# Reordering GpSimd's weight sums and row additions in batch 0, and the weave of the second product

### What is the reference?

```python
h = _layer_norm(x, ln_mlp_scale, ln_mlp_offset)
h = jax.nn.gelu(h @ w_fc1 + b_fc1, approximate=False) @ w_fc2 + b_fc2
return x + h
```

### What does the change do?

In batch 0 `weight_sums` is issued ahead of `rstd_mlp`, `affine_mlp` and `terms_lo` of the same block (in batch 1 as well). Sets of sums get their halves two blocks after they are made, so four sets are finished in batch 0 and the fifth in pair 0 of batch 1. Batch 0's four `add_crow_mlp` go from blocks 12 to 15 to blocks 7, 13 and 15 (two). In `fc1_pair` rows 2 and 3 of the first `fc2` come singly after B21 and B22 in place of after T1, and the second `fc2` is split around T4.

```diff
@@ -39,8 +39,8 @@
 NE = 14
 PRODUCTS, SUMS = 7, 7
 SUM_STEPS = (2, 5, 8, 11, 14, 17, 20, 23)
-SUMS_AHEAD = 5
-SUM_PAIRS = (1, 3, 4)
+SUMS_AHEAD = 4
+SUM_PAIRS = (0, 1, 3, 4)
 (E_B11, E_B21, E_B22, E_T1, E_T2, E_T3, E_T4) = range(0, NE, 2)
 M_LOOKS = 6
 
@@ -639,6 +639,8 @@
                 g.tensor_scalar(gh[:, n % 2, 0], g32[:, n % 2], up[:, UP_G:UP_G + 1], 1.0,
                                 ALU.mult, ALU.mult).then_inc(s_ghi, 1)
                 e = row_step(b, f)
+                if n in SUM_STEPS:
+                    weight_sums(SUM_STEPS.index(n))
                 if b + 1 < B:
                     if e in (1, 2):
                         rstd_mlp(k + e - 1)
@@ -652,10 +654,17 @@
                         terms_lo(2 * b + e // 12, True)
                     if e in (7, 13):
                         terms_lo(2 * b + e // 13, False)
-                if n in SUM_STEPS:
-                    weight_sums(SUM_STEPS.index(n))
-                if f >= 12:
-                    add_crow_mlp(TPB * b + f - 12)
+                if b:
+                    if f >= 12:
+                        add_crow_mlp(TPB * b + f - 12)
+                else:
+                    if f == 7:
+                        add_crow_mlp(0)
+                    if f == 13:
+                        add_crow_mlp(1)
+                    if f == 15:
+                        add_crow_mlp(2)
+                        add_crow_mlp(3)
 
         @block.scalar
         def _(act):
@@ -812,8 +821,8 @@
                         w_hi(k)
                 if n in (6, 12):
                     terms_hi(n // 12)
-                if n % 3 == 0 and n:
-                    sums_hi(n // 3 - 1)
+                if n >= 2 and n - 2 in SUM_STEPS:
+                    sums_hi(SUM_STEPS.index(n - 2))
             for b in range(1, B):
                 for i in range(NF):
                     k = NF * (b - 1) + i
@@ -1266,8 +1275,8 @@
                 for k in late_blocks(f):
                     w_lo(k)
                 rows_step(0, f)
-                if f % 3 == 0 and f:
-                    sums_lo(f // 3 - 1)
+                if f >= 2 and f - 2 in SUM_STEPS:
+                    sums_lo(SUM_STEPS.index(f - 2))
             dve.wait_ge(s_xlo, ATT)
             for b in range(1, B):
                 for i in range(NF):
@@ -1471,22 +1480,27 @@
                 else:
                     pe.wait_ge(s_gelu, FC)
                 product(b, kvp[1], s2, E_T2)
-                fc2(n - 2 if k else n - 1, (0, 1))
-                if k == 0:
+                if k:
+                    fc2(n - 2, (0, 1))
+                else:
+                    fc2(n - 1, (0, 1))
                     pe.wait_ge(s_xr, ATT)
                 product(b, acc[0], s1, E_T1)
-                fc2(n - 2 if k else n - 1, (2, 3))
                 pe.wait_ge(s_p1, k + 1)
                 product(b, kvp[0], a12, E_B21)
+                fc2(n - 2 if k else n - 1, (2,))
                 pe.wait_ge(s_comb, SUMS * k + 1)
                 product(b, kvp[1], s4, E_B22)
+                fc2(n - 2 if k else n - 1, (3,))
                 if k:
                     pe.wait_ge(s_comb, SUMS * k)
                 product(b, acc[1], s3, E_T3)
                 if k:
-                    fc2(n - 1)
+                    fc2(n - 1, (0, 1))
                 pe.wait_ge(s_comb, SUMS * k + 6)
                 product(b, acc[1], a22, E_T4)
+                if k:
+                    fc2(n - 1, (2, 3))
 
             def fc2(n, rows=range(TPB)):
                 b, r = divmod(n, FC)
```

### What did one profiled run look like?

How to read it: one execution, slowest core, us unless ns; L and a number is a source line. 1 busy time by engine, 2 the same in 40 slices (tenths; PEclk the granted TensorE clock), 3 DMA queues, 4 the chain that set the end, 5 groups by cost and what they waited for, 6 DMA issues and landing times.

```text
span 924.6 us, 13394 instructions
## 1 busy us (share of the span) xinstructions
PE 898.8 (97%) x4617; PEld 520.2 (56%) x4617; DVE 699.3 (76%) x1201; ACT 404.8 (44%) x1044; POOL 421.2 (46%) x432
## 2 busy tenths in 40 slices
PE   8999999999999999999999999988999999999998
PEld 6888534444445888833444444433456666666664
DVE  5988888887766898878888886675768857766445
ACT  2473475555553166266565565435313221221211
POOL 0581115464431680111656763285857754552113
PEclk9999999999999999999999999999999999999999
DMA  9945323456867515401444576703041221211001
GB/s 331 343 133 175 99 62 91 81 87 129 194 167 187 206 57 192 116 12 35 79 82 95 104 179 169 241 26 83 23 109 47 40 41 46 40 37 51 1 1 46
DMA packets 159048, 97.98 MB, mean 106 GB/s; under 512 B 129922, under 2 KB 130562, under 8 KB 157956
## 3 DMA queue, kind: packets, MB, share of 16 engines
q1 hardware_dynamic: 158404, 96.50, 39.8%
q10 hardware_dynamic: 576, 0.62, 0.2%
HBM read 61.18 MB, written 4.19 MB: 71 GB/s over the span
## 4 chain that ended last, share of the span: by engine, by line
PE 72%; issue 8%; DVE 8%; POOL 7%; ACT 2%; DMA 2%; SPq 0%; DVEq 0%; POOLq 0%
PE pair L1405 14%; PE acc L1427 14%; PE pair L1504 13%; PE kvp L1339 10%; PE kvp L1449 6%; PE pair L1361 5%; PE acc L1449 4%; PE kvp L1441 2%; DVE qk_bias L1245 2%; POOL x L568 2%; PE acc L1351 1%; ACT ls L743 1%; POOL qk_bias L639 1%; DVE mx L855 1%; PE kvp L1382 1%
## 5 line engine op out<-in xcount | busy, mean ns | idle before, releaser
L1504 PE MATMUL pair<-mreg,qk_bias 128*128 128x512 f16 x768 | 181.9, 381 | 12.1 <-DVE qk_bias L1245 11.6
L1405 PE MATMUL pair<-mreg,hT 128*128 128x512 f16 x768 | 171.6, 379 | 2.7 <-DMA hT<-xs 2.7
L1405 PEld LDWEIGHTS pair<-mreg,hT 128*128 128x128 f16 x768 | 74.6, 98 | 96.6 <-issue 4.4
L1504 PEld LDWEIGHTS pair<-mreg,qk_bias 128*128 128x128 f16 x768 | 74.5, 98 | 91.6 <-DVE qk_bias L1245 15.7
L743 ACT ACTIVATE ls<-ls,ntop 128x64 f32<-128x64 f32 x512 | 125.2, 333 | 0.0
L717 ACT ACTIVATE qk_bias<-qk_bias,vec,dn_f 128x512 f32<-128x512 f32 x48 | 39.1, 814 | 177.1 <-DVE qk_bias L1023 177.1
L1427 PE MATMUL acc<-vreg,pt_hi 128*128 128x512 f16 x512 | 115.7, 379 | 0.7 <-DMA pt_hi<-ph 0.7
L639 POOL TENSOR_SCALAR qk_bias<-qk_bias,up 128x512 f16<-128x512 f32 x64 | 49.5, 773 | 124.8 <-ACT qk_bias L717 123.6
L1245 DVE SCALAR_TENSOR_TENSOR qk_bias<-qk_bias,up 128x512 f16<-128x512 f32 x64 | 73.0, 1141 | 40.2 <-POOL qk_bias L639 39.2
L578 POOL TENSOR_TENSOR ls<-ls,tot 128x1024 f32<-128x1024 f32 x32 | 61.2, 1913 | 74.6 <-DVE tot L1066 74.6
L1427 PEld LDWEIGHTS acc<-vreg,pt_hi 128*128 128x128 f16 x512 | 50.0, 98 | 61.3 <-DMA pt_hi<-ph 1.4
(11 more groups left out here) (173 smaller groups left out, 1515.8 us busy)
## 6 DMA issues: line engine op xcount, KB each, us to landing
vreg<-weights_dram SPq DMA_DIRECT2D x48, 512.0 KB, 5.4
ls<-w_dram SPq DMA_DIRECT2D x48, 256.0 KB, 2.9
mreg<-weights_dram SPq DMA_DIRECT2D x15, 512.0 KB, 5.9
x<-x_dram SPq DMA_DIRECT2D x4, 1024.0 KB, 5.9
vreg<-w_dram SPq DMA_DIRECT2D x4, 1024.0 KB, 5.5
mreg<-w_dram SPq DMA_DIRECT2D x4, 1024.0 KB, 7.4
y_dram<-x SPq DMA_DIRECT2D x16, 256.0 KB, 2.0
qk_bias<-rows_dram SPq DMA_DIRECT2D x2, 256.0 KB, 6.0
```

Source lines behind the costliest of these rows:

```text
L1405: last = t_.matmul(pairs[slot][:, grp * BLK:(grp + 1) * BLK], hT[:, slot, half * C + c, :], m16[:, grp * GH:(grp + 1) * GH, b, c, mhalf, : ...
L1504: last = t_.matmul(pairs[q // 2][:, (q % 2) * BLK:(q % 2 + 1) * BLK], gh[:, n % 2, half, q * P:(q + 1) * P], w[:, whalf], start=(r == 0 an ...
```

### How long did it take before?

| | |
|---|---|
| median of 3 runs | 926.77 us |
| profiled execution, its own time | 926.42 us |
| its span | 924.6 us |
| TensorE busy | 898.8 us (97%) |
| VectorE busy | 699.3 us (76%) |
| GpSimd busy | 421.2 us (46%) |
| ScalarE busy | 404.8 us (44%) |
| TensorE's waits for L1245 from 590 us on | 11.6 us in 9 waits, the longest 3.6 us |
| MLP, batch 0 | 581.5 to 678.4 us of the span |
| MLP, batches 1 to 3 | 678.4 us to the end |

### What happened to the run time?

The edit hardly moved the run time (-0.31%).

The changed kernel takes 924.2 us (median of 20 runs, 922.51 to 926.4), the kernel before in the same sessions 926.94 (925.23 to 929.46): ratio 0.9969, 95% interval 0.9961 to 0.9978, so 2.7 us or 0.3% faster. I had forecast 920.0 us.

The account below looks back on a forecast made before the run. TensorE, busy 97% of the span, was taken to bound the kernel, so only its waits can be won. Terms 2.5 + 1.8 + 1.5 + 1.3 + 1.1 - 1.0 = 7.2 us gave 919.6, stated as 920.0 us, range 916.5 to 924.0.

Parts of the forecast that it names:

- With the sums first they fill that idle time: After blocks 2 and 8 of batch 0, four sums (2.9 us) would fill GpSimd's 3.54 us idle wait for VectorE's statistics.
- Blocks 2 to 6: Batch 0: win the 2.25 us wait after block 2 and the 0.75 us trailing it, give back 0.5: 2.5 us.
- Blocks 7 and 8: Batch 0: the sums' 2.9 us come off after block 8, a 1.26 us row addition enters block 7: net 1.8 us.
- The slow matmuls: Twelve matmuls after batch 0's longest wait take 4.26 us against 2.76; with the wait gone, 1.5 us should go.
- Block 12's row addition: Block 12 of batch 0 loses its row addition, winning 1.3 us of a 1.76 us wait.
- The last pair: The last pair's product comes 1.3 us earlier, covering the 1.06 us wait before the last second product: 1.1 us won.
- Pair 0 of batch 1: The low half of one set of sums, 1.27 us, moves ahead of output tiles TensorE waits for: 1.0 us lost.
- The weave gives nothing in pairs that never wait: The second product's quarters, woven more finely, give nothing in pairs where TensorE never waits.
- The feared 0.5 us in every pair: VectorE's two additions come 0.5 us late in each of 24 pairs, ending near 932 us; slower had 0.04.

### Why was the prediction wrong in size?

The prediction was that TensorE bounds the kernel and only its waits can be won; that holds. It gave the right direction, 7 us of gain to 920.0 us, and a range of 916.5 to 924.0; the kernel took 924.2 us, a gain of 2.7 us. In what follows, batch 0 is the stage from the first second product (`fc2`) to the first product of batch 1, and the rest what comes after it; the scaling is GpSimd's operation that makes the high half of GELU's output, and the root is the one it takes for batch 1's layer norm from VectorE's statistics. A wait "at block 8" is TensorE's wait ahead of the second product of that block.

**Main cause.** The gain comes from GpSimd's sums of weights going ahead of the root: that part alone takes 922.93 us (ratio 0.9959; the whole change has 0.9969, and the intervals overlap), and its two stages are 3.5 us shorter than those of the kernel before, 2.2 of it in batch 0. The terms of the prediction for this part (2.5, 2.9 and 1.5 us, all in batch 0) come to 6.9 us. The sums do not fill idle time for free. They now run beside VectorE's halves and normalisation, and both engines slow each other: four sums take 4.1 us in place of 2.9, VectorE's operations 1.13 to 1.21 us in place of 0.75, so the statistics that the root needs come 1.7 us later (5.19 us after the scaling in place of 3.45). With block 8's sums cut to one column, which leaves nearly all of their work out, the operations were back at 0.75 us and the statistics at 3.46 us, and TensorE's waits at blocks 8 and 9 were 0.72 and 0.73 us where the full sums in the same order left 1.10 and 2.08. The Trainium skill says on its page SBUF — State Buffer, in the section "SBUF: two separate sides", that VectorE's operations with two inputs in SBUF and GpSimd's operations that read SBUF take turns on a shared pair of ports: whichever starts first holds it for its whole instruction. The trace agrees in kind: while both run, from the second sum on, an instruction of either engine starts 1.05 to 1.24 us after the one ahead, a little less than the sum of the two alone (0.68 and 0.66 us from start to start). That the slowing comes from both engines running at once is shown by the cut sums; that it is the ports is the page's account, which no run here tests.

The failed step is "With the sums first they fill that idle time", the time in which GpSimd waits for the statistics, and with it the terms that I took from it, those of blocks 2 to 6 and of blocks 7 and 8 and the slow matmuls. Term by term:

- *Blocks 2 to 6, 2.5 us.* I took the whole wait of 2.25 us at block 3 and the 0.75 us at block 4. With the sums ahead and nothing else changed the first went from 2.25 to 1.14 us, 1.1 us, and the second stayed. It went only where the low half of the first set of sums left block 3 too, so in the changed kernel this term is 1.9 us.
- *Blocks 7 and 8, 1.8 us.* The working itself was off by 0.2: 2.9 us of sums less 1.26 us of row addition are 1.6. It came out at minus 1.1 us: the two waits were 0.71 and 3.58 us and are 3.31 and 2.08. The later one lost 1.5 us and not 2.9. The earlier one grew by 2.6 us where I had counted 1.26: the row addition gives 1.2 us of it (moved on, the wait is 2.10 us), the moved low half of a set 1.0 us (put back, 2.33 us; it held up GpSimd's operation on the variance, 1.13 us in place of 0.19), and the sums ahead 0.4 us, as they slow the low half of GELU that TensorE waits for from 0.75 to 1.13 us (with them cut the wait is 0.72 us).
- *The slow matmuls, 1.5 us.* They stayed: 4.45 us after the changed kernel's 2.08 us wait, and a granted clock of 0.61 from 647.8 to 652.2 us, so part of the time at the lower of its two levels (1.2 GHz, the upper is 2.4). The mean granted clock of a whole execution, 0.998 in the traces with one such stretch and 1.000 in the one with none, was below 1.000 in 19 of 20 executions of the changed kernel. Making one wait shorter was no sure way to lose them.
- *Block 12's row addition, 1.3 us.* Right, and somewhat more: the 1.76 us wait at block 13 is gone. With the halves of the sums back in their old blocks 0.35 us of it stays, so the last part belongs to the low half that left block 12.
- *The last pair, 1.1 us.* 0.44 us. The last product starts only 0.6 us earlier (913.14 against 913.77 us), since the product ahead of it starts 0.7 us later (911.19 against 910.52 us), and what follows waits for VectorE, which is at a low half of GELU until 914.6 us in both kernels.
- *Pair 0 of batch 1, minus 1.0 us.* Minus 1.7 us: with all halves back in their old blocks, the fifth set's in batch 0, the rest of the kernel took 244.92 us in place of 246.58. The output tile's wait grew by 1.20 us, and one of 0.61 us followed.
- *The weave gives nothing in pairs that never wait.* Right: alone its ratio is 0.9996, with 1 inside the interval. The feared 0.5 us in every pair didn't come; there is one new wait of 0.8 us in batch 1.

The measured terms come to about 1 us together. Three waits of batch 1 for GELU's low half, 1.5 us together, which the prediction did not count, gave way to two of 1.0 us. The two stages of the traces are 2.3 us shorter; what makes up the remaining 0.7 us or so was not taken apart.

In the traces the whole change gives 1.2 us less than the sums alone, and for one reason: the moved halves of the sums. Put back, they make batch 0 longer by 0.5 us and the rest shorter by 1.7, both stages are then within 0.05 us of those with the sums alone, and the kernel takes 923.07 us. The moved row additions cancel: block 7's costs 1.2 us and block 12's gives 1.2; with the one in block 7 moved on to the later blocks the kernel takes 922.37 us.

A second error lies beneath the first: I priced the waits one by one. With block 8's sums cut, 1.7 us of waits there went and batch 0 became 0.25 us shorter in the traces, as blocks 10 and 13 took them back. So without the slowing, too, this place alone would not have brought the forecast gain. Why block 13's wait grows by just 0.56 us was not taken apart.

### What carries over to other kernels?

Before moving work of GpSimd into its idle time, look at what VectorE does in that stretch: if it runs operations with two SBUF inputs, and above all if GpSimd is waiting for VectorE, expect much less than its length: here 2.9 us of sums moved won 1.1 us at one place and 1.5 us at the other. A block whose next result is already late (here 0.7 us) should get nothing new: a row addition of 1.26 us there made the wait 1.2 us longer, and the same work was free at the end of the stage, where GpSimd idled 7 us (with one more addition moved there the rest took 246.60 us, 246.58 without). When a bundle is timed, time its strongest part by itself: here, in the stages of the traces, the other parts took back 1.2 of the 3.5 us that one of them gave.

### What did the runs show of the hardware?

The slow matmuls did not follow the length of the wait. After waits of 1.10 and 2.08 us, 7.4 us apart, twelve matmuls took 4.45 us; after waits of 2.10 and 2.08 us, as far apart, they took 2.76 at full clock. Their price is nearly the same each time, 1.4 to 1.7 us, and they can turn up at another wait: with block 8's sums cut they came behind block 13's 2.11 us.

They did not even follow the program. The kernel before and the one with block 8's sums cut behind the root run the same instructions up to block 2, and both wait 2.25 us after it. In the first, twelve matmuls took 2.76 us behind that wait, at a granted clock of 1.00 from 609.8 to 614.2 us; in the second 4.16 us, at 0.66 from 610.0 to 614.2 us. Over ten executions of the second kernel, the five with a mean granted clock of 1.000 took 922.59 to 924.52 us and the five with 0.996 or 0.998 took 924.66 to 927.75 us. The changed kernel's 20 executions show no such split (five at 0.996 took 923.8 us on average, fourteen at 0.998 924.3 us). The traces say what the mean clock of an execution means here: it is 1.000 in the one without slow matmuls after a wait, 0.998 in the six with one such stretch, 0.996 in the one with two. So one trace with or without slow matmuls does not tell what an edit did to them.

A GpSimd operation on one column took 1.13 us in place of 0.19 when it began during a 1.25 us VectorE operation with two SBUF inputs.
